# Four-head attention: the sixth weighing round folded into the fifth, with the last key tile cut over three column groups

### Which function is being tuned?

```python
Q = (nx @ Wq.T).reshape(B, S, H, dk).transpose(0, 2, 1, 3)     # S = 2048, H = 4, dk = 32
Kc = nx @ Wkc.T
Vc = nx @ Wvc.T
scores = jnp.einsum('bhsd,btd->bhst', Q, Kc) * scale
attn = jax.nn.softmax(scores, axis=-1)
out = jnp.einsum('bhst,btd->bhsd', attn, Vc)
out = out.transpose(0, 2, 1, 3).reshape(B, S, d) @ Wo.T
```

### What was edited?

There are five rounds instead of six, and GpSimd makes five sums for tiles 0 to 13, as before. The fifth round (tiles 12, 13, 14) moves from slot 19 to slot 20, which is slot 4 of the next query tile. VectorE no longer writes a sum of tiles 14 and 15 to a buffer of its own: it waits for GpSimd's fifth sum and adds tiles 14 and 15 to it, one add after the other, with a wait between them. Tile 15 is weighed at the end of the fifth round by three matmuls of 176, 168 and 168 columns, one in each of the three column groups. The ring of three sum buffers is now counted through from tile to tile.

```diff
--- before.py
+++ after.py
@@ -47,12 +47,13 @@
 PAIRS = NT // 2
 HELD = 8
 PARTS = 3
-ROUNDS = [(0, 1, 2), (3, 4, 5), (6, 7, 8), (9, 10, 11), (12, 13, 14), (15,)]
-PIECES = [(0, 1), (2, 3, 4), (5, 6, 7), (8, 9, 10), (11, 12, 13), (14, 15)]
+ROUNDS = [(0, 1, 2), (3, 4, 5), (6, 7, 8), (9, 10, 11), (12, 13, 14)]
+PIECES = [(0, 1), (2, 3, 4), (5, 6, 7), (8, 9, 10), (11, 12, 13)]
 NR = len(ROUNDS)
-POOL_PIECES = NR - 1
+LONE = NT - 1
+LONE_CUTS = [(0, 176), (176, 344), (344, 512)]
 SUM_RING = 3
-ROUND_SLOT = (8, 8, 14, 14, 19, 19)
+ROUND_SLOT = (8, 8, 14, 14, 20)
 MU = HM * T // 512
 MAX_BANKS = (0, 1, 5)
 SCORE_BANKS = (2, 3, 4)
@@ -154,7 +155,7 @@
 
 def round_of(t):
 
-    return [r for r, tiles in enumerate(ROUNDS) if t in tiles][0]
+    return min(t // PARTS, NR - 1)
 
 
 def piece_of(t):
@@ -696,16 +697,16 @@
 
             def whole_sum(i, p, first):
 
-                tiles = PIECES[p]
-                o = sp[:, p % SUM_RING, :]
+                tiles, n = PIECES[p], i * NR + p
+                o = sp[:, n % SUM_RING, :]
                 held = lambda t: pm[:, t // 2 % HELD, t % 2 * HM * P:(t % 2 + 1) * HM * P]
-                if not (first and p < SUM_RING):
-                    pool.wait_ge(round_done, i * NR + p - SUM_RING + 1)
+                if n >= SUM_RING:
+                    pool.wait_ge(round_done, n - SUM_RING + 1)
                 pool.wait_ge(p_whole, i * NT + tiles[1] + 1)
                 ins = pool.tensor_tensor(o, held(tiles[0]), held(tiles[1]), ALU.add)
                 if len(tiles) == 3:
                     ins.then_inc(sum_step, 1)
-                    pool.wait_ge(sum_step, i * (POOL_PIECES - 1) + p)
+                    pool.wait_ge(sum_step, i * (NR - 1) + p)
                     pool.wait_ge(p_whole, i * NT + tiles[2] + 1)
                     ins = pool.tensor_tensor(o, o, held(tiles[2]), ALU.add)
                 ins.then_inc(sum_ready, 1)
@@ -717,7 +718,7 @@
                 pool.tensor_tensor(xl[g], xnT[:, tokens(g)], xh[g].bitcast(F32), ALU.subtract).then_inc(xl_ready, 1)
 
             def shared_tile(i, parity, first=False, more=True):
-                for p in range(POOL_PIECES):
+                for p in range(NR):
                     whole_sum(i, p, first)
                 if 0 <= i - HALVES_TILE < ES:
                     expert_halves(i - HALVES_TILE)
@@ -1023,10 +1024,12 @@
 
             def last_sum(i):
 
-                dve.wait_ge(round_done, i * NR + NR - SUM_RING)
+                n = i * NR + NR - 1
+                dve.wait_ge(sum_ready, n + 1)
                 dve.wait_ge(p_whole, i * NT + NT)
-                dve.tensor_tensor(sp[:, (NR - 1) % SUM_RING, :], pm[:, (PAIRS - 1) % HELD, 0:HM * P],
-                                  pm[:, (PAIRS - 1) % HELD, HM * P:2 * HM * P], ALU.add).then_inc(last_sum_ready, 1)
+                o = sp[:, n % SUM_RING, :]
+                link(dve.tensor_tensor(o, o, pm[:, LONE // 2, 0:HM * P], ALU.add))
+                dve.tensor_tensor(o, o, pm[:, LONE // 2, HM * P:2 * HM * P], ALU.add).then_inc(last_sum_ready, 1)
 
             def shared_out(i):
 
@@ -1390,8 +1393,8 @@
                 if t % 2 == 0 and not first:
                     last = t + 1
                     act.wait_ge(round_done, (i - 1) * NR + round_of(last) + 1)
-                    if piece_of(last) < POOL_PIECES:
-                        act.wait_ge(sum_ready, (i - 1) * POOL_PIECES + piece_of(last) + 1)
+                    if last < LONE:
+                        act.wait_ge(sum_ready, (i - 1) * NR + piece_of(last) + 1)
                     else:
                         act.wait_ge(last_sum_ready, i)
                 act.activation(pm[:, t // 2, t % 2 * HM * P:(t % 2 + 1) * HM * P], bank(SCORE_BANKS[n % 3]), ACT.Exp,
@@ -1877,13 +1880,20 @@
                     pe.wait_ge(p_whole, i * NT + t + 1)
                     pe.matmul(bank(6)[DM * g:DM * (g + 1), :], qkv[:, t, D + DM:D + 2 * DM],
                               pm[:, t // 2 % HELD, t % 2 * HM * P:(t % 2 + 1) * HM * P],
-                              start=(t < PARTS), stop=(t + PARTS >= NT), skip_group_check=True)
-                if r < POOL_PIECES:
-                    pe.wait_ge(sum_ready, i * POOL_PIECES + r + 1)
+                              start=(r == 0), stop=False, skip_group_check=True)
+                if r < NR - 1:
+                    pe.wait_ge(sum_ready, i * NR + r + 1)
                 else:
+                    pe.wait_ge(p_whole, i * NT + NT)
                     pe.wait_ge(last_sum_ready, i + 1)
-                pe.matmul(bank(6)[DM * PARTS:P, :], ones[:, 0:DM], sp[:, r % SUM_RING, :], start=(r == 0), stop=(r == NR - 1),
-                          skip_group_check=True).then_inc(round_done, 1)
+                ins = pe.matmul(bank(6)[DM * PARTS:P, :], ones[:, 0:DM], sp[:, (i * NR + r) % SUM_RING, :], start=(r == 0),
+                                stop=(r == NR - 1), skip_group_check=True)
+                if r == NR - 1:
+
+                    for g, (a, b) in enumerate(LONE_CUTS):
+                        ins = pe.matmul(bank(6)[DM * g:DM * (g + 1), a:b], qkv[:, LONE, D + DM:D + 2 * DM],
+                                        pm[:, LONE // 2, HM * P + a:HM * P + b], start=False, stop=True, skip_group_check=True)
+                ins.then_inc(round_done, 1)
 
             def turn_rows(i):
                 pe.wait_ge(oT_ready, i + 1)
```

### What did one profiled run look like?

How to read it: one execution, slowest core, us unless ns; L and a number is a source line. 1 busy time by engine, 2 the same in 40 slices (tenths; PEclk the granted TensorE clock), 3 DMA queues, 4 the chain that set the end, 5 groups by cost and what they waited for, 6 DMA issues and landing times.

```text
span 707.0 us, 12513 instructions
## 1 busy us (share of the span) xinstructions
PE 616.3 (87%) x4496; PEld 411.4 (58%) x4497; DVE 485.6 (69%) x1130; ACT 353.1 (50%) x713; POOL 333.9 (47%) x351
## 2 busy tenths in 40 slices
PE   2877689984976799988799999999999998798996
PEld 1465479953756366655465555455556543587885
DVE  7465244441866569678878789888887973678776
ACT  0543255532574445553377676677666756332221
POOL 6344400036303433453478878887787878032000
PEclk9997899998997799999899999999999999999998
DMA  9600102211000000000000000000000000000001
GB/s 303 280 1 27 48 16 60 59 53 37 1 0 1 1 2 2 2 2 2 1 1 0 1 1 1 1 1 0 1 1 1 1 1 0 1 1 15 1 16 30
DMA packets 16599, 17.31 MB, mean 24 GB/s; under 512 B 1696, under 2 KB 15008, under 8 KB 16160
## 3 DMA queue, kind: packets, MB, share of 16 engines
q1 hardware_dynamic: 15520, 14.48, 6.2%
q0 software_dynamic: 1024, 2.10, 1.0%
HBM read 11.34 MB, written 5.24 MB: 23 GB/s over the span
## 4 chain that ended last, share of the span: by engine, by line
PE 68%; DVE 18%; ACT 5%; issue 4%; another core or an unknown queue 2%; DMA 2%; POOL 1%; SPq 0%; DVEq 0%
PE ps L1878 12%; PE ps L1868 9%; PE ps L1858 7%; PE ps L1615 5%; PE ps L1598 4%; PE ps L2007 4%; DVE region L1011 3%; PE ps L1662 3%; PE ps L1771 2%; PE ps L1998 2%; PE ps L1996 2%; PE ps L1997 2%; PE ps L1652 2%; PE ps L1787 1%
## 5 line engine op out<-in xcount | busy, mean ns | idle before, releaser
L1011 DVE TENSOR_REDUCE region<-ps 128x1 f32<-128x512 f32 x256 | 160.6, 682 | 38.6 <-PE ps L1858 38.2
L1397 ACT ACTIVATE region<-ps 128x512 f32<-128x512 f32 x256 | 138.2, 600 | 58.5 <-PE ps L1868 58.4
L705 POOL TENSOR_TENSOR region<-region 128x512 f32<-128x512 f32 x80 | 109.0, 1365 | 42.3 <-ACT region L1397 38.6
L1868 PE MATMUL ps<-qmr,kr 98*128 98x512 f32 x256 | 111.9, 441 | 2.6 <-ACT region L1397 1.8
L1858 PE MATMUL ps<-kr,qmr 96*128 96x512 f32 x256 | 102.8, 411 | 2.1 <-DVE region L1011 1.6
L1885 PE MATMUL ps<-region,ones 128*32 128x512 f32 x192 | 92.9, 606 | 2.5 <-DVE region L1028 2.5
L1878 PE MATMUL ps<-region 128*32 128x512 f32 x512 | 93.1, 607 | 0.0
L710 POOL TENSOR_TENSOR region<-region 128x512 f32<-128x512 f32 x64 | 82.1, 1283 | 11.8 <-ACT region L1397 7.9
L1868 PEld LDWEIGHTS ps<-qmr,kr 98*128 98x128 f32 x256 | 48.7, 191 | 54.2 <-issue 28.4
L1615 PE MATMUL ps<-region 128*128 128x128 f32 x272 | 42.9, 311 | 24.8 <-ACT region L1256 15.7
L1858 PEld LDWEIGHTS ps<-kr,qmr 96*128 96x128 f32 x256 | 49.0, 193 | 15.6 <-DVE region L1011 9.1
(11 more groups left out here) (281 smaller groups left out, 1202.2 us busy)
## 6 DMA issues: line engine op xcount, KB each, us to landing
region<-in_w SPq DMA_DIRECT2D x2, 2048.0 KB, 12.6
slots_in<-zeros SPq DMA_DIRECT2D x1, 1536.0 KB, 9.1
region<-slots_in SPq DMA_DIRECT2D x6, 256.0 KB, 2.8
slots_out<-og SPq DMA_DIRECT2D x6, 256.0 KB, 2.4
e<-in_e SPq DMA_DIRECT2D x1, 1152.0 KB, 15.4
x<-in_x SPq DMA_DIRECT2D x4, 256.0 KB, 3.6
out<-y SPq DMA_DIRECT2D x4, 256.0 KB, 2.3
e<-in_e SPq DMA_DIRECT2D x1, 576.0 KB, 16.4
```

The source lines that it names most:

```text
L705: ins = pool.tensor_tensor(o, held(tiles[0]), held(tiles[1]), ALU.add)
L1011: dve.tensor_reduce(mxp[:, u // HM, u % HM:u % HM + 1], bank(b), AX.X, ALU.max).then_inc(mx_read, 1)
L1397: act.activation(pm[:, t // 2, t % 2 * HM * P:(t % 2 + 1) * HM * P], bank(SCORE_BANKS[n % 3]), ACT.Exp, scale=SCM).then_inc(p_whole, 1)
L1868: pe.matmul(bank(SCORE_BANKS[n % 3]), kr[0:M_ROWS, t * P:(t + 1) * P], qr[0:M_ROWS, parity, :], start=True, stop=True).then_inc(st_filled, 1)
```

### How fast was the old version?

| what | value |
|---|---|
| median of 3 runs (lowest, highest) | 714.38 us (709.99, 714.71) |
| profiled execution | 709.45 us, span 707.0 us |
| TensorE / VectorE / ScalarE / GpSimd busy, share of the span | 87% / 69% / 50% / 47% |
| busy in 355 to 457 us (102 us of the attention): TensorE, VectorE, ScalarE, GpSimd | 101.0, 81.1, 69.9, 81.9 us |
| VectorE idle before its maxima (L1011), 355 to 591 us | 36.8 us, of which 36.3 us until TensorE's L1858 |
| two slots of TensorE without a round, start of L1868 | 406.29 and 406.76 us |

### Did it help?

Run time went up by 1.5%.

The changed kernel takes 721.87 us (median of 10 runs, 716.89 to 724.61) against 710.37 us for the kernel before in the same runs. The ratio is 1.0154, 95% interval 1.0121 to 1.0187: slower by 1.5%. A few executions of a kernel come out slower at a lower clock, and the ratios leave these out, so a ratio is not exactly the quotient of the two medians beside it. The profiled execution took 719.83 us with a span of 717.7 us, against 709.45 and 707.0 us before.

What follows compares the result with a forecast made beforehand. TensorE was taken to bound the stage; 7 tiles x -0.4 us + 8 x 0.3 us + 1 us at the end = about +0.6 us, so no change: 714 us, range 708 to 719.

Steps and rivals of the forecast that it cites:

- What bounds the stage: Attention stage: TensorE busy without a gap in nearly every stretch, chain of waits along its matmuls; a tile about 15.9 us.
- The saving of 0.55 us a tile by the dropped round: Sixth round's 0.86 us on TensorE replaced by cuts of about 0.3 us; at most 8 to 9 us over 16 tiles.
- The length of the two adds: VectorE's last sum: second add 0.68 us plus a wait; with a projection, adds from 408.29 to about 409.75, some 0.4 us gained.
- The sum late by 0.8 us without the collision, in a tile without a projection: Sum's matmul 0.8 us late, not beside the other three; eats the 0.55 us saving and some 0.3 us more.
- The end: Last query tile, where TensorE already waits for the last add: second add and cuts behind the sum cost about 1 us.
- VectorE's load felt through the three banks of the maxima: VectorE's idle time before its maxima (36 us, 2.4 us a tile) halves, and the three banks make it felt.
- The count of tiles: About seven of the fifteen tiles after the first have an extra projection; the sum took 7 gaining and 8 losing.

### Why was the prediction wrong?

The forecast was 714 us within 708 to 719 us, no change; the kernel takes 721.87 us, 1.5% more than before (ratio 1.0154, interval 1.0121 to 1.0187). The main cause is VectorE's second add: it runs against an add of GpSimd and takes 1.65 to 1.76 us in 14 of the 16 query tiles, where it takes 0.69 us alone. The sum for the last weighing round of a query tile so comes about 1 us later than two adds would make it, and TensorE waits. With GpSimd's first add of each query tile cut to 32 columns, both adds of VectorE kept, the kernel took 708.26 us against 715.61 us before, ratio 0.9894 (0.9808 to 0.998): without the collision the same change is a gain.

- **What bounds the stage: right.** TensorE's chain was said to bound the attention, with VectorE's last sum as the thing that could break into it. In the changed kernel the chain of waits goes through the last sum's two adds.
- **The saving of 0.55 us a tile by the dropped round: right.** With VectorE's second add taken out, a tile with a projection takes 15.32 us instead of 15.90, 0.58 us less. The cuts cost 0.39 us behind a sum that is on time (413.46 to 413.85, in a run that holds GpSimd's first add back until VectorE's last sum is done) and nothing beside a late one.
- **The length of the two adds: wrong, and this is the step that failed.** The second add was priced at 0.68 us like the first, with no term for GpSimd, so that the sum would be ready about 1.46 us behind the first one's start. It is ready after 2.39 us (409.56 to 411.95). In a tile with a projection, where the sum was said to fit nearly, the round then takes 2.16 us instead of the 1.28 us that it takes with GpSimd's add cut short. A gain of 0.4 us a tile became a loss of about 0.3 us (16.19 for 15.90). In a tile without one the loss is 0.9 us (16.63 for 15.73) instead of 0.3 us. From the first query tile's last sum to the sixteenth's that makes 7.7 us: six tiles lose 0.3 us, five 0.85 to 0.92 us, and the other four 1.5 us together.
- **The sum late by 0.8 us without the collision, in a tile without a projection: right in kind, too dark in size.** With GpSimd's add cut short, so that both adds of VectorE run at full speed, such a tile takes 15.65 us, no worse than the 15.73 us before, as the cuts then run beside the late sum. The forecast had 0.3 us lost.
- **The end: the term was too small.** About 1 us was put on the last tile's sum; it is 1.65 us (1.72 us from the last sum's start to the expert stage before, 3.37 us after). TensorE waits 4.16 us there instead of 2.52 us, and behind that wait its granted clock is lower. The second add with its wait makes 0.81 us of the 1.65 us; the other 0.84 us stand behind the sum, where its matmul and the cuts take 1.82 us at the lower clock and the matmul alone took 0.98 us before. In the expert stage the lower clock leaves another 0.9 us.
- **VectorE's load felt through the three banks of the maxima: did not come.** It had no price in the sum. VectorE's idle time before its maxima was to halve; on the page it falls from 38.6 to 32.9 us, and the waits of TensorE's weight loads for these maxima fall too, from 9.1 to 7.1 us.
- **The count of tiles: wrong, with little weight.** About seven of fifteen tiles were said to have a projection at this place; in the trace of before nine of the fifteen have one, 0.6 us ahead of the add. With nine and six the prediction's own prices give -0.8 us instead of +0.6 us, no change either way.
- **The later slot** has no share in the loss: the kernel before with its last two rounds a slot later, and nothing else, took 712.02 us against 713.92 us (ratio 0.9955, 0.9916 to 0.9995).

The collision was there to be read in the trace of before:

```profile
425.95 1.28 POOL L705 TENSOR_TENSOR region<-region 128x512 f32<-128x512 f32 x1
425.99 1.40 DVE L1050 TENSOR_TENSOR region<-region 128x128 fp32r<-128x128 f32 x1
...
569.59 1.28 POOL L705 TENSOR_TENSOR region<-region 128x512 f32<-128x512 f32 x1 [1.92 <-ACT region L1397]
...
569.91 1.51 DVE L1028 TENSOR_TENSOR region<-region 128x512 f32<-128x512 f32 x1
```

VectorE's small subtraction L1050 takes 0.28 us at 410.08 and 1.40 us at 425.99, where GpSimd's add has started just before it, and the last sum's add itself once takes 1.51 us, at 569.91. The add had been priced by its usual 0.68 us, which holds because it mostly starts 0.06 or 0.07 us before GpSimd's (408.29 and 408.35, 424.19 and 424.26). A second add behind it has no such luck: GpSimd's add is already there and goes first. The Trainium skill has a rule for this in "SBUF — State Buffer", section "SBUF: two separate sides": of a VectorE instruction with two inputs in SBUF and a GpSimd instruction that reads SBUF, the one that starts first holds the ports that they share for its whole length. The traces agree: 1.66 us beside GpSimd's add, 0.69 us alone, while the maxima, which read PSUM, keep their 680 ns beside it.

### What carries over to other kernels?

Price an added VectorE operation by what GpSimd does at the moment at which it would run, not by its median: an add of two SBUF operands lost about 1 us in the 14 tiles in which GpSimd's add stood ahead of it, and a chain of two gives GpSimd its turn in between. Moving GpSimd out of the way of one operation only helps if the next two-input operation of VectorE doesn't take the blow; with GpSimd's first add held back until VectorE's last sum was done, a subtraction of 0.28 us became 1.37 us and the time stayed at 722.45 us. When a sum feeds matmuls that could run beside others, being late costs the wait and the lost overlap both: the round took 1.28 us with the sum on time and 2.16 us without.

### What did the runs show of the hardware?

In the changed kernel the two engines take turns at whole adds. In the tile at 409 us VectorE's first add (from 409.56, 0.68 us) is not slowed, GpSimd's pair beside it takes 3.44 us where it took 2.57 us behind both adds of VectorE (with GpSimd's first add held back until VectorE's last sum is done), and VectorE's second add takes 1.67 us. GpSimd's two adds one by one:

```profile
409.63 1.77 POOL L706 TENSOR_TENSOR region<-region 128x512 f32<-128x512 f32 x1 [1.18 <-ACT region L1400]
...
411.36 1.71 POOL L706 TENSOR_TENSOR region<-region 128x512 f32<-128x512 f32 x1
```

The four adds end in turn: VectorE's at 410.24, GpSimd's at 411.40, VectorE's at 411.95, GpSimd's at 413.07. That they are held apart by turns is read from these times; what decides whose turn it is was not tried on its own.

Behind the longer wait at the end of the attention TensorE ran slower. The windows around the end of the attention (busy time of each engine, then the granted clock) of the changed kernel, and of the kernel before at the same place:

```profile
608.00:613.00 5.00, 1.29 (x7) 0.15 (x6) 4.65 (x15) 0.81 (x2) 0.86 (x2) 0.83 0.00 0
613.00:617.00 4.00, 3.55 (x12) 1.68 (x13) 1.47 (x7) 1.56 (x2) 0.00 (x0) 0.50 0.02 4
```

```profile
604.00:606.00 2.00, 1.48 (x4) 0.60 (x5) 1.63 (x7) 0.40 (x1) 0.00 (x0) 1.00 0.00 0
606.00:610.00 4.00, 2.99 (x15) 2.11 (x14) 1.65 (x5) 2.68 (x4) 0.00 (x0) 1.00 0.00 0
```

After the wait of 4.16 us the granted clock was 0.50 for 4 us, the lower of the two levels, and the first matmuls of the expert stage took 0.63 us; after the 2.52 us before it stayed at 1.00, with 0.40 us for the same matmuls. The other four runs show the same. Behind the last sum TensorE waited 2.74 us in the kernel before with the later slot, and the clock stayed at 1.00; it waited 3.69 us with the second add taken out and 4.16 us in the other two, and the clock was 0.50. From the first matmul of the expert stage to the end of the span the two kernels at 1.00 took 101.50 and 101.53 us, the four at 0.50 took 102.29 to 102.52 us. The length of the wait alone does not decide it: with GpSimd's first add held back, 0.50 was also granted behind a wait of 1.74 us in the middle of the attention.
